# Routing batch 0 alone, resident split expert weights, and one dequantisation stream up to x1

**Profiler page.** How to read it: one execution, slowest core, us unless ns; L and a number is a source line. 1 busy time by engine, 2 the same in 40 slices (tenths; PEclk the granted TensorE clock), 3 DMA queues, 4 the chain that set the end, 5 groups by cost and what they waited for, 6 DMA issues and landing times.

```text
span 767.1 us, 11654 instructions
## 1 busy us (share of the span) xinstructions
PE 717.6 (94%) x3514; PEld 333.1 (43%) x3514; DVE 536.8 (70%) x907; ACT 400.9 (52%) x649; POOL 10.0 (1%) x11
## 2 busy tenths in 40 slices
PE   3159999999999899999999999999999999999997
PEld 3143444343444344445554444444444444444443
DVE  6489849777497899577678677767767676145757
ACT  3188858377583477547665645535455362122222
POOL 4000000000000000000000000000000000000000
PEclk9559999999999999999999999999999999999999
DMA  9552132151201521111121111111111130023232
GB/s 212 115 195 96 30 98 69 58 219 41 85 0 66 180 72 67 56 56 55 55 82 55 57 55 43 39 56 55 56 50 33 55 137 0 1 111 131 81 117 110
DMA packets 32790, 60.33 MB, mean 79 GB/s; under 512 B 5096, under 2 KB 5480, under 8 KB 32688
## 3 DMA queue, kind: packets, MB, share of 16 engines
q1 hardware_dynamic: 31568, 53.92, 21.9%
q0 software_dynamic: 1184, 5.96, 3.2%
HBM read 51.48 MB, written 8.39 MB: 78 GB/s over the span
## 4 chain that ended last, share of the span: by engine, by line
PE 86%; DVE 6%; DMA 3%; ACT 2%; issue 1%; SPq 1%; DVEq 0%; ACTq 0%
PE ps L994 27%; PE ps L996 27%; PE ps L995 27%; DMA reg_b<-in_x 3%; PE ps L1095 1%; PE ps L1064 1%; PE ps L1138 1%; PE ps L1078 1%; DVE suma L761 1%; DVE reg_a L677 1%; ACT term L475 1%; DVE bst L656 1%; SPq L343 0%; PE ps L1046 0%; PE ps L1047 0%
## 5 line engine op out<-in xcount | busy, mean ns | idle before, releaser
L475 ACT ACTIVATE term<-codes,tbias 128x512 f32<-128x512 int32 x290 | 190.3, 714 | 13.1 <-DMA codes<-in_unit_codes 12.4
L994 PE MATMUL ps<-reg_b,reg_c 128*128 (+1 forms) x448 | 169.8, 379 | 1.6 <-DVE reg_b L907 1.6
L995 PE MATMUL ps<-reg_b,reg_c 128*128 (+1 forms) x448 | 169.8, 379 | 0.0
L996 PE MATMUL ps<-reg_b,reg_c 128*128 (+1 forms) x448 | 169.8, 379 | 0.0
L761 DVE SCALAR_TENSOR_TENSOR suma<-term,suma 128x512 f32<-128x512 f32 x174 | 119.5, 687 | 16.5 <-ACT term L475 14.3
L915 DVE SCALAR_TENSOR_TENSOR reg_d<-ps,reg_d 128x512 f32<-128x512 f32 x56 | 38.6, 690 | 113.2 <-PE ps L996 106.4
L580 ACT ACTIVATE reg_d<-reg_d 128x512 f16<-128x512 f32 x56 | 35.4, 632 | 113.3 <-DVE reg_d L915 113.3
L994 PE MATMUL ps<-reg_c,reg_d 128*128 128x512 f16 x224 | 84.9, 379 | 0.0
L996 PE MATMUL ps<-reg_c,reg_d 128*128 128x512 f16 x224 | 84.9, 379 | 0.0
L995 PE MATMUL ps<-reg_c,reg_d 128*128 128x512 f16 x224 | 84.9, 379 | 0.0
L576 ACT ACTIVATE reg_d<-ps 128x512 f32<-128x512 f32 x56 | 33.3, 595 | 76.2 <-PE ps L996 76.1
(11 more groups left out here) (141 smaller groups left out, 895.8 us busy)
## 6 DMA issues: line engine op xcount, KB each, us to landing
codes<-in_unit_codes SPq DMA_DIRECT2D x42, 256.0 KB, 2.7
scl<-in_unit_scales SPq DMA_DIRECT2D x84, 128.0 KB, 2.9
reg_b<-in_w SPq DMA_DIRECT2D x9, 1024.0 KB, 5.1
codes<-in_attn_codes SPq DMA_DIRECT2D x16, 256.0 KB, 2.7
m_store<-reg_c POOLq DMA_DIRECT2D x2, 2048.0 KB, 8.0
reg_e<-m_store SPq DMA_DIRECT2D x12, 256.0 KB, 4.5
reg_e<-in_x SPq DMA_DIRECT2D x12, 256.0 KB, 4.4
out<-reg_e SPq DMA_DIRECT2D x12, 256.0 KB, 2.4
```

The lines of the kernel that those rows point to most:

```text
L475: nc.scalar.activation(term[:, e, :], codes_k, ACT.Relu, bias=tbias[:, ws, e:e + 1], scale=NF4_TERMS[e][0] * (WS if ws else 1.0)).then_inc ...
L994: mm(dst, stationary(0), moving(0), start=first, stop=False)
L995: mm(dst, stationary(0), moving(1), start=False, stop=False)
L996: return mm(dst, stationary(1), moving(0), start=False, stop=last)
```

**Timings so far.**

| | before |
|---|---|
| median of 3 runs | 770.79 us (768.81 to 773.58) |
| span of the profiled execution | 767.1 us |
| TensorE busy | 717.6 us, 94% |
| VectorE busy | 536.8 us, 70% |
| ScalarE busy | 400.9 us, 52% |
| GpSimd busy | 10.0 us, 1% |
| DMA | 60.33 MB, mean 79 GB/s |

**Computes.**

```python
xn = layernorm(x)                        # x: 2 batches x 1024 tokens x 512, f32
# quantised branch: 4-bit codes -> table value * block scale, plus LoRA
attn = (q(xn) + k(xn) + v(xn)) / 3.0
x1 = xn + o(attn)
s = x1 + down(silu(gate(x1)) * up(x1))   # hidden width 1792 = 14 units of 128
# routed branch, 3 experts, top 2
ratio = mean(|xn| of text tokens) / (mean(|xn| of vision tokens) + 1e-8)   # per batch
scores = softmax(concat(xn, ratio) @ gate_w + gate_b)
top_val, top_idx = top_k(scores, 2); top_val /= sum(top_val) + 1e-8
for i in range(2):
    j = top_idx[:, 0, i]                 # one expert for a whole batch: token 0's choice
    moe += top_val[..., i] * (act_j(xn @ w1[j] + b1[j]) @ w2[j] + b2[j])
out = x + s * silu(moe)
```

**Modification.**

- x is loaded so that a partition holds eight neighbouring tokens of a batch; batch 0's tiles first, then all three experts' w1 in two column halves, then w2, then batch 1's tiles. Small constants are fetched by ScalarE's and GpSimd's queues.
- Batch 0 alone is normalised (by GpSimd), transposed and routed ahead of the experts. Batch 1's statistics, transposes, splits and routing stand in `between`, between the ticks of passes 0 and 1.
- All weights of the three experts are split once into `wexp` and stay there; TensorE addresses them by a register that holds the routed index.
- The attention pieces and the nine pieces of the first three FFN units are one list (`VEC_TICK`, `SCA_TICK`) dealt over the 64 expert ticks and 16 x1 ticks by weights. C's matmuls stand at the last expert ticks.
- The pass loops are unrolled; the mix is stored tile by tile.

```diff
-X_LOADS = [(t, 1) for t in range(8)] + [(8, 4), (12, 4)]
+X_LOADS = [(0, 1), (1, 1), (2, 2), (4, 2), (6, 2), (8, 4), (12, 4)]
+TICK_WEIGHTS = ([0] * 10 + [3] * 6 + [2.5] * 8 + [2] * 8 + [2] * 8 + [3.5] * 8 + [2.2] * 8
+                + [0, 3, 3, 3, 5, 5, 5, 3.5] + [2.9] * 16)
+VEC_TICK, SCA_TICK = (lambda v, s: (v, followed(s, v)))(
+    *(lambda v, s: (dealt(v, TICK_WEIGHTS), s))(*dequant_orders(0, NPIECE + 9, NPIECE)))
+C_TICK = [TICKS - 4, TICKS - 3, TICKS - 2, TICKS - 2]
...
+            for q in range(5):
+                load_x(q)
+            for h in range(2):
+                for e in range(E):
+                    sp.dma_start(w1_stage[e][:, :, h * HF:(h + 1) * HF],
+                                 w1[e, :, h * HF:(h + 1) * HF].rearrange("(k p) f -> p k f", p=P)).then_inc(w1_in[h][e], 16)
+            sp.wait_ge(xt_ps, TPB)
+            sp.wait_ge(abs_act, TPB // 2)
+            sp.wait_ge(abs_vec, TPB // 2)
+            for e in range(E):
+                if e == 2:
+                    sp.wait_ge(w1_ready, E + 1)
+                sp.dma_start(w2_stage[e], w2[e, :, :].rearrange("(k p) f -> p k f", p=P)).then_inc(w2_in[e], 16)
+            load_x(5)
+            load_x(6)
...
         @block.gpsimd
+            nc.gpsimd.memset(b2r[0:33, :], 0.0).then_inc(b2_zero, 1)
+            gp.dma_start(b1t[:, :, :], b1).then_inc(b1_in, 16)
+            for dst, src in ((ascl[:, :, :], attn_scales), (la[0:3 * R, :], lora_a), (la[64:64 + R, :], lora_bt3),
+                             (lb[0:3 * R, :, :], lora_bt), (lb[64:64 + R, :, :], lora_a3)):
+                gp.dma_start(dst, src).then_inc(attn_in, 16)
+            gp.wait_ge(b2_zero, 1)
+            for row in (0, 32):
+                gp.dma_start(b2r[row:row + 1, :], b2).then_inc(b2_in, 16)
+            def normalise(g):
+                t0, n = X_LOADS[g]
+                for t in range(t0, t0 + n):
+                    gp.wait_ge(rstd_ready, t + 1)
+                    nc.gpsimd.tensor_scalar(xs[:, t, :], xs[:, t, :], mv[:, t, 0:1], rstd[:, t:t + 1], ALU.subtract,
+                                            ALU.mult).then_inc(xn_ready, 1)
+            for g in range(5):
+                normalise(g)
...
         @block.vector
             abs_sums(0)
+            for e in range(E):
+                w1_low(0, e)
             router(0)
+            below_largest(0)
+            for e in range(E):
+                w1_low(1, e)
+            def between(n, i):
+                if n == 0 and i in (1, 3, 5):
+                    w2_low(i // 2)
+                if n == 0 and i == 6:
+                    coefficients(0)
+                if n == 0 and i >= 8:
+                    stats(i)
+                    aggregate(i)
+                if n == 1 and i == 0:
+                    inverse(8, 8, 5)
+                if n == 1 and i < 8:
+                    token_low(8 + i, (6, 3)[i % 2])
+                if n == 1 and i == 8:
+                    abs_sums(1)
+                if n == 1 and i == 11:
+                    router(1)
+                if n >= 2 and i == 4:
+                    stack_low(n - 2)
+                for p, step in VEC_TICK[16 * n + i]:
+                    piece(p, step)
...
         @block.tensor
+            def between(tick):
+                n, i = tick // 16, tick % 16
+                if n == 1 and i < 8:
+                    if i:
+                        pe.wait_ge(xt_lo, 8 + i - 1)
+                    if i == 1:
+                        pe.wait_ge(out0_read, 8)
+                    transposes(8 + i, (6, 3)[i % 2])
+                if n == 1 and 2 <= i < 10:
+                    router(8 + i - 2)
+                if n == 1 and i == 10:
+                    strengths(1)
+                for i in range(KT):
+                    if tick == C_TICK[i]:
+                        c_tile(i)
...
+            for n in range(2 * B):
+                b, choice = n // 2, n % 2
+                pe.wait_ge(idx_ready, n + 1)
+                j = pe.value_load(idx[0:1, n:n + 1], min_val=0, max_val=E - 1)
+                def w_of(w, h, k, f0, width):
+                    return wexp[:, w, bass.ds(j, 1), h, k, f0:f0 + width].rearrange("p a f -> p (a f)")
+                if n == 0:
+                    pe.wait_ge(w1_ready, E)
+                for t in range(2 * KT):
+                    c, f = t // KT, t % KT
+                    if n == 0 and t == 2:
+                        pe.wait_ge(w1_ready, 2 * E)
```

More of the change, by code:

```diff
@@ L85, with dealt, followed, dequant_orders @@
 HIGH = 8
+def dealt(seq, weights):
+    ends = [round(len(seq) * sum(weights[:i]) / sum(weights)) for i in range(len(weights) + 1)]
+    return [seq[a:b] for a, b in zip(ends, ends[1:])]
+def followed(sca_seq, vec_parts):
+    at, parts, done = {step: i for i, step in enumerate(sca_seq)}, [], 0
+    steps = [s for vec in vec_parts for s in vec]
+    seen = 0
+    for vec in vec_parts:
+        seen += len(vec)
+        for k, n in steps[:seen + 1]:
+            if n <= ADDS or n == LOW:
+                done = max(done, at[k, min(n, NTERM - 1) if n <= ADDS else HIGH] + 1)
+        parts.append(sca_seq[sum(map(len, parts)):done])
+    return parts
+def dequant_orders(first, last, merged_only):
+    vec, sca = [], []
+    for p in range(first, last):
+        after = [(p - 1, n) for n in (SCALE, LORA, LOW)] if p > first else []
+        if p - 1 < merged_only:
+            after = after[0:2]
+        vec += [(p, 1)] + after[0:1] + [(p, 2)] + after[1:2] + [(p, 3), (p, 4)] + after[2:3] + [(p, 5)]
+        sca += [(p, e) for e in range(NTERM)] + ([(p - 1, HIGH)] if len(after) == 3 else [])
+    vec += [(last - 1, SCALE), (last - 1, LORA), (last - 1, LOW)]
+    sca += [(last - 1, HIGH)]
+    return vec, sca
+VEC_SEQ, SCA_SEQ = dequant_orders(0, 3, 0)
+VEC_UNIT = {n: dealt(VEC_SEQ, [1] * n) for n in (3, 4)}
+SCA_UNIT = {n: followed(SCA_SEQ, VEC_UNIT[n]) for n in VEC_UNIT}
+TICKS = 2 * B * 16
+TICK_WEIGHTS = ([0] * 10 + [3] * 6 + [2.5] * 8 + [2] * 8 + [2] * 8 + [3.5] * 8 + [2.2] * 8
+                + [0, 3, 3, 3, 5, 5, 5, 3.5] + [2.9] * 16)
+VEC_TICK, SCA_TICK = (lambda v, s: (v, followed(s, v)))(
+    *(lambda v, s: (dealt(v, TICK_WEIGHTS), s))(*dequant_orders(0, NPIECE + 9, NPIECE)))
+MERGE_TICK = {p: t for t, steps in enumerate(VEC_TICK) for p, n in steps if n == LORA}
+AHEAD = 2
+ABA_TICK = ([2] + [MERGE_TICK[4 * m] + AHEAD for m in range(KT - 1)], [3] + [MERGE_TICK[4 * m + 3] + AHEAD for m in range(KT - 1)])
+UBA_TICK = {p: MERGE_TICK[p - 2] + 1 for p in range(NPIECE + 2, NPIECE + 9)}
+UBA_TICK[NPIECE] = UBA_TICK[NPIECE + 1] = MERGE_TICK[NPIECE - 1]
+C_TICK = [TICKS - 4, TICKS - 3, TICKS - 2, TICKS - 2]
 def build(nc, x, attn_codes, attn_scales, attn_scales_o, unit_codes, unit_scales, lora_bt, lora_a,
@@ L193, in build @@
         attn_in = sem("attn_in")
+        b1_in = sem("b1_in")
+        b2_in = sem("b2_in")
+        b2_zero = sem("b2_zero")
+        b2_step = sem("b2_step")
+        w1_in = [[sem(f"w1_in{h}{e}") for e in range(E)] for h in range(2)]
+        w2_in = [sem(f"w2_in{e}") for e in range(E)]
+        w1_hi = sem("w1_hi")
+        w1_ready = sem("w1_ready")
+        w2_hi = sem("w2_hi")
+        w2_ready = sem("w2_ready")
         raw_zero = sem("raw_zero")
@@ L215, in build @@
         idx_ready = sem("idx_ready")
[L217 to L223, removed]
+        coef_ready = sem("coef_ready")
         pre_ps = sem("pre_ps")
@@ L279, in build @@
         block = ctx.enter_context(nc.Block())
[L281 to L297, removed]
@@ L301, in build @@
[L301 to L310, removed]
@@ L380, in _, with load_x @@
[L380 to L391, removed]
+            def load_x(q):
+                t, n = X_LOADS[q]
+                sp.dma_start(xs[:, t:t + n, :], x_tiles[t // TPB][:, t % TPB:t % TPB + n, :]).then_inc(x_in[q], 16)
@@ new lines, in _ @@
+            load_x(5)
+            load_x(6)
+            sp.wait_ge(setup_done, 2)
+            for p in range(NPIECE):
+                m, k = p // 4, p % 4
+                sp.wait_ge(amerged, p + 1)
+                sp.dma_start(codes[:, k, :], attn_codes[m, k, :, :]).then_inc(acodes_in[k], 16)
+                if k == 3:
+                    for half in range(2):
+                        sp.dma_start(scl[64 * half:64 * half + 64, 2, :],
+                                     attn_scales_o[m:m + 1, half, :].to_broadcast([64, PC])).then_inc(ascl_in, 16)
@@ new lines, in load_unit @@
+            def load_unit(u, k):
+                sp.dma_start(codes[:, k, :],
+                             unit_codes[col(u, 1), k, :, :].rearrange("a p c -> p (a c)")).then_inc(ucodes_in[k], 16)
+                for half in range(2):
+                    sp.dma_start(scl[64 * half:64 * half + 64, k, :],
+                                 unit_scales[col(u, 1), k, half, :].to_broadcast([64, PC])).then_inc(uscl_in[k], 16)
+            for k in range(3):
+                sp.wait_ge(amerged, 4 + NPIECE - 4 + k + 1)
+                if k == 2:
```

(227 more changed lines are left out.)

720 lines of the change are left out of this document (318 added, 402 removed).

**Estimate beforehand.** The prediction took TensorE to bound the kernel (94% busy) everywhere but in the head. Sum: 770.8 - 29 + 9 + 2 - 2 + 3 = 754 us, called 752, range 738 to 768.

**Effect.** Run time went up by 0.95%.

| | before | after |
|---|---|---|
| median | 770.94 us (4 runs) | 778.91 us (4 runs, 776.64 to 779.07) |
| ratio to before | | 1.0095, 95% interval 1.0075 to 1.0115 |
| span of the profiled execution | 767.1 us | 776.7 us |
| TensorE busy | 717.6 us | 720.3 us |
| VectorE busy | 536.8 us | 523.9 us |

The change made the kernel slower, by about 1%. TensorE's work is the same within 3 us and the span is 9.6 us longer, so the loss is waiting and not work. The first reading is a table by stage. The first fence is of the kernel before, the second of the changed kernel; each row is one stage: start and end, length, busy us (and instructions) of TensorE, its weight loads, VectorE, ScalarE and GpSimd, granted clock, DMA share, GB/s. The rows are the four expert passes (the last with C) and the x1 stage.

A forecast was written before the change was run, and what follows sets the result against it.

The forecast's parts named there:

- The head: Before the experts: they start at 31 us instead of about 60, once batch 0's tokens and w1 land; -29 us.
- the deduction from 754 to 752 for lighter work: C work and lighter x1 ticks could give a little more than the sum, so 752 instead of 754 us.
- way to a slower kernel: GpSimd slow, head ends at 45 us, denser VectorE stretches expert stage 15 us: 782 us; slower by over 1%, chance 0.06.
- The waits in single ticks: VectorE and ScalarE: nearly the same work in 29 us less, VectorE some 85% busy, in fixed order; +3 us.
- Batch 1's transposes and router on TensorE: Between expert matmuls: batch 1's 32 transposes and 64 router matmuls now stand there, at full clock about +9 us.
- The clock at the start of the experts: At the first expert matmuls: TensorE's clock must rise there, about +2 us.
- C among the last ticks: Last expert matmuls: C's work moves among them, and 2 of about 3 us TensorE lost there come back; -2 us.

**Why the prediction was wrong.**

The prediction was 752 us, 19 less than before; the measured time was 8 us more than before. The main cause of the slower kernel is three waits that the new order of work made, each removed by a small edit of its own. Sending the first attention codes ahead of w2 took 5.1 us off, putting one reciprocal a tick earlier 5.4 us, and moving batch 0's normalising to VectorE, which let GpSimd end its bias split before the w1 splits, 4.7 us. All three together brought the kernel from 1.0095 of the time before to 0.9947, and in the traces they gave 15.3 us, more than the 9.6 us by which the span had grown.

Between the forecast change (-19 us) and the one in the traces (+9.6) lie some 28 us. The head has 16 of them, passes 0 and 1 have 7, C has 2, pass 2 has 2, whose cause was not tried, and 2 are the deduction from 754 to 752 for lighter work, of which the stages from x1 on gave 0.4. Point by point:

- **The head, forecast -29 us, measured -13.** This is the step that failed most. The prediction took the experts' start before as 60 us, where the trace has 57.2, and set the start after at 31 us by the arrival of the weights, at 180 to 200 GB/s. The experts began at 44.2. The transfers were no limit: they ran at 285 to 345 GB/s from 5 to 20 us, and tokens and w1 were there by 21 us and not 27. What held the head were engines. The prediction named GpSimd's slowness only as its way to a slower kernel and put no price on it in its sum, though the change gave it eight tiles. The runs price it: without GpSimd's bias split the experts began at 40.5 us (3.7 less), with batch 0 normalised on VectorE besides at 36.3 (4.2 less), and with the router's weights split later, so that VectorE did not wait for a constant until 13.3 us, at 31.1 (5.2 less). So 31 us could be reached, but in another order and in kernels that leave out the experts' second bias; where its split would go in a complete kernel was not tried.
- **The waits in single ticks, forecast +3 us, measured about 16 with the half clock that came behind them.** The prediction saw that fixed order costs something and sized it by VectorE's load (85%). The waits are not a matter of load; VectorE is busy only 34 of 56 us in pass 0 and 41 of 61 in pass 1. They are two places. ScalarE's first dequantisation term stood behind tick 0, and its codes behind a transfer that SyncE could not issue for 13.6 us, until VectorE's fourth w1 split had freed its buffer: pass 0 fell from 56.0 to 50.4 us when the codes went first. And the reciprocal stood behind a tick's two table loads and two activations: pass 1 fell from 61.1 to 55.7 us when it went one tick earlier; 3.2 us of wait for the first tile were still left there. These three make 14 of the 16 us.
- **Batch 1's transposes and router on TensorE, forecast +9 us.** The mechanism was right and the size too high: the ticks of pass 1 that carry them are 3.2 us instead of 2.6, some 5 us over eight ticks. The 9 us were half of what both batches' had taken before, part of it at the lower clock level.
- **The clock at the start of the experts, forecast +2 us, measured +0.9.** The changed kernel's first tick took 4.8 us; the first tick before took 3.9, and a tick at the full clock 2.6, so most of this was already paid. The clock fell twice more, in the waits at 55 and 102 us, which the prediction did not have.
- **C among the last ticks, forecast -2 us, measured nothing.** Pass 3 with C took 64.7 us before and 64.8 after. TensorE waited 1.7 us for C's last piece before and 2.0 us after, and once more 1.8 us for an activation earlier in the pass.
- **The forecast's way to a slower kernel, 782 us.** It had GpSimd and a head that ends at 45 us, which is what happened, and a stretched expert stage, which also happened, though by order and by waits and not by a VectorE denser than TensorE's ticks. That its time was near the measured one is luck in this part. The measured ratio, 1.0095, lies just within the 1% to which the prediction gave a chance of 0.10; faster had 0.84.

**What to carry to other kernels.**

When work is moved earlier, list for each engine what its first instructions in the new place wait for, and where those transfers stand in their queue and what that queue itself waits for: in an engine that runs in order, one early term that needs late data stops everything behind it. Price the engine that the work moves to by its own rate, and then look for what it stops on its neighbour; GpSimd's small operation on one partition held one VectorE split for 3 us. Passes 0 and 1, in which VectorE and ScalarE were at most 69% busy, still lost some 16 of 117 us to three waits, and removing one wait may show nothing while a second one hides it, as the later split of the router's weights did until GpSimd's bias split was gone.

**What the runs showed of the hardware.**

- A VectorE operation that meets a GpSimd one can stand still until that one ends: 128x1024 splits of 1.15 us took up to 4.10 us, two normalised tiles 5.69 instead of 1.00 us, and a 128x12 operation 3.06 instead of 0.18 us. The Trainium skill, "SBUF — State Buffer", section "Who interferes with whom", names this for two SBUF inputs and for `tensor_scalar` when it runs in a mode that uses both ports. The trace shows the stop for both kinds of operation; no row shows in which mode the second kind ran.
- The stop was not always for the whole operation. The first two w1 splits, beside GpSimd's scaling and cast, took 3.62 us together instead of 2.36, and a 128x16 product with both inputs in SBUF took 0.72 us instead of 0.17, though GpSimd's scaling ran on for 0.8 us behind it.
- Beside GpSimd's normalising in pass 1 there was hardly any stop. There, from 105 to 128 us, the six of VectorE's table additions that add onto a running sum in SBUF took 0.82 us on average instead of 0.69, two scalings kept 0.68, and GpSimd needed 18.58 us for eight tiles instead of 8 x 2.07. By the cited rule they should have stopped for whole instructions; the measurement decides, and why the cases differ was not tried.
- GpSimd normalises a 128x512 f32 tile in 2.07 to 2.08 us, VectorE in 0.5 us. Scaling 33 partitions of 1536 columns took GpSimd 4.10 us.
- TensorE's matmuls ran at 0.43 us (the 1.2 GHz level) behind the idle stretches of 10.7, 3.5 and 6.6 us that ended at 44, 59 and 110 us, and at 0.22 us (2.4 GHz) later in the same tick. Behind the 3.2 us wait of the kernel with the earlier reciprocal they ran at 0.22 us at once, and the granted clock stayed at 1.00.
